# Moving merges, a residual add and one load within the fixed orders of a two-layer network on one core

## The chip, the cores and the metric

The kernel runs on one core of a Trainium2 chip. The metric is device time in microseconds of one launch. Engines are named as in the profile: PE (TensorE, matmuls; PEld its weight loads), DVE (VectorE), ACT (ScalarE), POOL (GpSimd) and SP (SyncE, which here only issues DMAs).

## The reference

The input x has 8 sequences of 128 tokens with 512 features, 1024 tokens in all, in fp32. Two blocks are added to it in turn:

- Block 1: a linear layer of 512 x 512 with 8 low-rank experts of rank 16 (router logits, top 2, softmax over them); on its output an "approximate" branch (an up and a gate projection to 128 features, powers 1 to 6 of the gate's distance to a point, each with its own 128 x 512 weights) plus a gated feed-forward layer of 1248 hidden features (silu(gate) * up, then down). x becomes x plus the sum.
- Block 2: a linear layer of 512 x 512 with bias and a low-rank term of rank 16, chosen per sequence from 32 slots; then a gated feed-forward layer of 1376 hidden features (w1 gate, w3 up, w2 down), each of its three matrices with a low-rank addition of rank 16 times 2.0. x becomes x plus the result.

```
x = x + attn(cond(x, ids))                       # block 1
h1 = x2 @ (w1 + 2 B1 A1)^T;  h3 = x2 @ (w3 + 2 B3 A3)^T
x = x + (silu(h1) * h3) @ (w2 + 2 B2 A2)^T       # block 2, x2 = cond2(x)
```

## The kernel before, in words

Features lie on the 128 partitions and tokens along the rows, in two halves of 512 tokens. Each fp32 operand is kept as two fp32r parts, "hi" (a rounded copy, made by ACT) and "lo" (the rest, a subtraction on DVE, line 773), and each product is three matmuls: lo x hi, hi x lo, hi x hi (`product`, lines 1281 to 1283, and `fast_product`, lines 1418 to 1420, on TensorE).

**Weights.** All large weights are cut into "pieces" of 128 x 512 values (256 KB), loaded by the SP queue in one fixed order into a ring of four slots of the tile `raw`. The list `SLOT` (lines 77 to 95) says which slot each piece takes. A piece is loaded when the piece that had its slot before has been split (`w_ready`, line 365).

**Feed-forward layers.** The hidden features are worked through in chunks of 128; layer 1 has 10 chunks (phases of 5 and 5), layer 2 has 11 (phases of 6 and 5). Most chunks take seven products of half size in place of eight (a Strassen-Winograd scheme): `fast_chunk` runs p6, p5, p2, p7, then a hook `after()`, then p1 of the next chunk, p3 and p4. p3 waits for DVE's `add_b` (line 971), p4 for DVE's `add_d` (line 975). `sums` (lines 943 to 948) makes the weights' sums on DVE. Chunks 0 and 1 of layer 2 are done as plain products (`classic`). After the first phase its down product runs in 10 or 12 half steps (`half_step`), with the down weights as "half pieces" in the two buffers of `DW`; their results are added to x by `pass_add` (line 1006), four adds for each of two passes. The second phase's down weights are "full pieces", used by `down` at the end.

**Merging low rank into weights.** In layer 2 the low-rank additions are put into the weights before these are split. TensorE computes the addition (`merge_up` for a chunk's gate and up pieces, four matmuls at line 1510; `merge_half`, two matmuls at line 1523; `merge_full`, one at line 1531), then DVE adds it to the raw piece (`merge_chunk` line 1020, `merge_piece` line 1025), then ACT and DVE split the piece. DVE counts these merges in `merged`, always in the order chunks 0 to 5, half pieces 0 to 5, chunks 6 to 10, full pieces 0 to 4. On TensorE each merge waits for an earlier count, which frees its bank. `merge_up(c)` also waits for `su_ready`: the stack SU, loaded by POOL into `su_raw` six times, two chunks each, copied by ACT (`su_hi`) and corrected by DVE (`su_lo`, line 1010).

**Order.** Each engine's instructions stand in one order, written out by hand, and each engine works strictly through its own; they meet through semaphores. There is no planner. The change moves calls inside these orders: on POOL the first su_raw load (line 384); on DVE `merge_half(4)` and `pass_add(1, 0)` (lines 1229, 1230) and the last merges (lines 1254 to 1266); on TensorE `merge_up(2)` (line 1618), `merge_up(6)` and `merge_up(7)` (lines 1638 to 1641) and the `merge_full` calls (lines 1648 to 1654). ACT's order stays: in chunk 10 of layer 2 it is full_hi(0), copy_bc, full_hi(1), the copy of G for chunk 9, copy_e, full_hi(2), silu, full_hi(3), silu, and so on (lines 748 to 758), where full_hi(j) waits until full piece j is merged.

Of the kernel before, what the change touches and what calls it, by code (L numbers as in the profile page):

```python
# [9 lines left out]
F32R = mybir.dt.float32r  # L10
# [68 lines left out]
for _s in range(2):  # L79
    for _ph, (_c0, _n) in enumerate(PHASES[_s]):  # L80
        for _i in range(_n):
            P_CHUNK[_s].append(len(SLOT))
            SLOT += [0, 1] if _i % 2 == 0 else [3, 2]
        if _ph == 0:
            P_HALF.append(len(SLOT))
            SLOT += [2, 3, 2, 3, 2] if _s == 0 else [0, 1, 2, 3, 2, 3]
        else:
            P_FULL.append(len(SLOT))
            SLOT += [2, 3, 0, 1, 2]
    if _s == 0:  # L90
        P_S13 = len(SLOT)
        P_S2 = P_S13 + 1
        P_W2 = P_S2 + 4
        SLOT += [3, 0, 1, 2, 3, 0, 1, 2, 3]
# [33 lines left out]
def build(nc, x, ids_b, slot_ids, small, pieces, lora_a, lora_b, stk_up, out):  # L128
    with ExitStack() as ctx:
        def sb(name, shape, dt=F32):  # L130
            return ctx.enter_context(nc.sbuf_tensor(name, shape, dt))
# [7 lines left out]
        HT_AT, G_AT = AT, AT + 14 * SLOT_BYTES  # L139
        sb("arena", [P, 26 * SLOT_BYTES // 4])  # L140
        HT = nc.alloc_sbuf_tensor_at("HT", [P, 7, 2, 2, N], F32R, offset=HT_AT)
# [9 lines left out]
        ga_raw = sb("ga_raw", [P, BATCH * KC * RANK])  # L151
        S13 = sb("S13", [KS, D], F32R)
        S2 = sb("S2", [KS, 4 * D], F32R)
        SU = sb("SU", [KS, 4 * P], F32R)
        su_raw = sb("su_raw", [KS, 4 * P])
        WR = sb("WR", [P, KC, 2, EXPERTS], F32R)
        sm = sb("sm", [P, S_COLS])
# [3 lines left out]
        slot_f = sb("slot_f", [1, 3, BATCH])  # L161
        slot_ok = sb("slot_ok", [1, BATCH], I32)
        warm = sb("warm", [P, P], BF16)
        unused = sb("unused", [P, 1])
        coef = sb("coef", [P, ORDERS])
        lang = sb("lang", [P, BATCH, EXPERTS])

        lg = sb("lg", [P, BATCH, EXPERTS])
# [42 lines left out]
        LOW2B = (4, 1)  # L211
        MERGEB = (6, 7, 6, 7, 0)
        BASE2 = ((5, 6, 7, 0), (2, 3, 4, 5))
# [161 lines left out]
        def _(pool):  # L375
            pool.dma_start(sm[:], small).then_inc(small_in, 16)
            pool.dma_start(idb[:], ids_b).then_inc(ids_in, 16)
            pool.dma_start(slot_i[:], slot_ids).then_inc(slots_in, 16)

            pool.wait_ge(slots_ok, 1)  # L380
            for b in range(BATCH):
                s = pool.value_load(slot_ok[0:1, b:b + 1], min_val=0, max_val=SLOTS - 1)
                pool.dma_start(ga_raw[:, b * KC * RANK:(b + 1) * KC * RANK], lora_a[s]).then_inc(lora_a_in, 16)
            pool.dma_start(su_raw[:], stk_up[0]).then_inc(su_in, 16)
            pool.wait_ge(t_ready, 4)
# [376 lines left out]
        def _(dve):  # L762
# [267 lines left out]
            def merge_full(j):  # L1030
                merge_piece(P_FULL[1] + j, MERGE_FULL + j, MERGEB[j])

# [194 lines left out]
            merge_half(3)  # L1227
            half_lo(1, 3)
            merge_half(4)
            pass_add(1, 0)  # L1230
            half_lo(1, 4)
# [17 lines left out]
            for c in range(7, 10):  # L1249
                steady(1, c)  # L1250
                if c < 9:
                    merge_chunk(c + 2)
                else:
                    merge_full(0)
                    merge_full(1)
                mul1(1, c)
            mul0(1, 9)
            full_lo(1, 0)
            g_lo(1, 9)
            add_b(1, 10)  # L1260
            merge_full(2)
            full_lo(1, 1)
            add_d(1, 10)
            merge_full(3)
            full_lo(1, 2)
            full_lo(1, 3)
# [11 lines left out]
        def _(pe):  # L1278
# [248 lines left out]
            def merge_full(j):  # L1527
                pe.wait_ge(merged, MERGE_FULL + max(j - 1, 0))
                if MERGEB[j] == BANK_E:
                    pe.wait_ge(copied_e, fast(1, 10) + 1)  # L1530
                pe.matmul(PB[MERGEB[j]], S2[:, chunk(6 + j)], S2[:, S2_B:S2_B + D], start=True, stop=True).then_inc(merge_done, 1)

# [82 lines left out]
            classic(0, 0, 0, base_ready, HALVES * KC + 4)  # L1615
            classic(0, 0, 1, low_mul, HALVES + 2)
            classic(0, 1, 0, base_ready, 3 * KC + 1)
            merge_up(2)
            classic(0, 1, 1, base_ready, 3 * KC + 2)
# [15 lines left out]
            for n in range(12):  # L1635
                if n in (2, 4, 6):
                    merge_half(2 + n // 2)
                if n == 7:
                    merge_up(6)
                if n == 9:  # L1640
                    merge_up(7)
                if n == 11:
                    p1(1, 6, pass_added, 8 + 2)
                half_step(1, n, ready[n // 6])
            fast_chunk(1, 6, lambda: merge_up(8), (pass_added, 8 + 5), (pass_added, 8 + 6))
            for c in range(7, 9):
                fast_chunk(1, c, lambda: merge_up(c + 2), next_free=(silu[0], unit(1, c - 1) + 1))
            def merge_two(j):
                merge_full(j)
                merge_full(j + 1)  # L1650

            fast_chunk(1, 9, lambda: merge_two(0), next_free=(silu[0], unit(1, 8) + 1))
            fast_chunk(1, 10, lambda: merge_two(2))
            merge_full(4)
            pe.wait_ge(merged, MERGE_FULL + 4)
# [99 lines left out]
```

## Time and profile before

| | us |
|---|---|
| median of 3 runs | 455.86 (455.78 to 455.97) |
| the profiled execution, its time | 455.78 |
| its span, first to last instruction | 454.1 |
| PE busy | 448.8 (99%), 2033 matmuls |
| PEld busy | 368.5 (81%) |
| DVE busy | 301.3 (66%) |
| ACT busy | 196.2 (43%) |
| POOL busy | 17.2 (4%) |
| mean granted TensorE clock | 1.000 |

Busy is the time in which an engine had an instruction under way. In a timeline row a matmul's duration overlaps the next one's, so the pace is read from start to start. A row with xN stands for N instructions in a row. What stands in brackets is the engine's idle time before it and what ended it; Lnnn is the line of the kernel, often a helper's.

### The profile page before, as it was taken

The numbers are of one execution on the slowest core, as the hardware profiler recorded it, in microseconds if no ns is written. First come the engines' busy times: TensorE is split into PE (matmuls) and PEld (weight loads), VectorE is DVE, ScalarE is ACT, GpSimd is POOL, SyncE is SP. The second block draws the span as 40 slices with busy tenths as digits, with TensorE's granted clock in tenths as the row PEclk, the third lists the DMA queues.
The fourth block names the chain that finished last, engine by engine and source line by source line (L and its number), as shares of the span: only waits on it lengthen the run. The fifth ranks groups of instructions, "written<-read, shape, count | busy, mean of one in ns | idle before, by whom it ended". The sixth has DMA issues, their size and how long they took to land.

```text
span 454.1 us, 5522 instructions
## 1 busy us (share of the span) xinstructions
PE 448.8 (99%) x2033; PEld 368.5 (81%) x2033; DVE 301.3 (66%) x455; ACT 196.2 (43%) x302; POOL 17.2 (4%) x37
## 2 busy tenths in 40 slices
PE   9999999999999999999999999999999999999997
PEld 7788888888887878887888888878878778888786
DVE  5756799677865356776676238988862567887631
ACT  6364442355563124655444437365541124664300
POOL 1004000240000000000000000000000000000000
PEclk9999999999999999999999999999999999999999
DMA  8406100122101321122530010222201122111022
GB/s 294 132 0 189 62 1 0 37 80 66 51 1 46 94 69 46 48 69 67 148 101 35 17 48 16 70 66 52 79 4 41 54 92 65 46 56 62 1 94 91
DMA packets 16266, 29.42 MB, mean 65 GB/s; under 512 B 2224, under 2 KB 2496, under 8 KB 16240
## 3 DMA queue, kind: packets, MB, share of 16 engines
q1 hardware_dynamic: 14976, 27.01, 18.9%
q0 software_dynamic: 1264, 2.07, 1.7%
q8 instruction: 16, 0.26, 0.2%
q14 instruction: 10, 0.08, 0.1%
HBM read 26.97 MB, written 2.10 MB: 64 GB/s over the span
## 4 chain that ended last, share of the span: by engine, by line
PE 97%; DVE 2%; issue 1%; ACT 0%; DVEq 0%
PE PS L1281 18%; PE PS L1282 18%; PE PS L1283 18%; PE PS L1418 13%; PE PS L1419 13%; PE PS L1420 13%; PE PS L1510 1%; PE PS L1344 1%; PE PS L1295 0%; PE PS L1569 0%; PE PS L1579 0%; PE PS L1580 0%; PE PS L1523 0%; PE PS L1293 0%; PE PS L1567 0%
## 5 line engine op out<-in xcount | busy, mean ns | idle before, releaser
L1418 PE MATMUL PS<-HT,WU 128*128 128x512 f32 x266 | 104.4, 392 | 1.4 <-PE PS L1283 0.6
L1419 PE MATMUL PS<-HT,WU 128*128 128x512 f32 x266 | 103.7, 390 | 0.0
L1420 PE MATMUL PS<-HT,WU 128*128 128x512 f32 x266 | 103.5, 389 | 0.0
L1418 PEld LDWEIGHTS PS<-HT,WU 128*128 128x128 f32 x266 | 49.9, 188 | 14.2 <-issue 1.4
L1420 PEld LDWEIGHTS PS<-HT,WU 128*128 128x128 f32 x266 | 49.9, 188 | 10.6
L1419 PEld LDWEIGHTS PS<-HT,WU 128*128 128x128 f32 x266 | 50.0, 188 | 10.0
L400 ACT ACTIVATE WU<-raw 128x256 fp32r<-128x256 f32 (+2 forms) x48 | 42.1, 884 | 26.2 <-DVE raw L948 8.7
L773 DVE TENSOR_TENSOR WU<-raw,WU 128x256 fp32r<-128x256 f32 (+2 forms) x49 | 48.5, 995 | 5.4 <-ACT WU L400 5.2
L400 ACT ACTIVATE PS<-PS 128x512 f32<-128x512 f32 x38 | 22.1, 582 | 67.1 <-PE PS L1420 67.0
L1282 PE MATMUL PS<-G,DW 128*128 128x512 f32 (+1 forms) x122 | 47.1, 386 | 0.0
L1281 PE MATMUL PS<-G,DW 128*128 128x512 f32 (+1 forms) x122 | 47.1, 386 | 0.0
L1283 PE MATMUL PS<-G,DW 128*128 128x512 f32 (+1 forms) x122 | 47.1, 386 | 0.0
L773 DVE TENSOR_TENSOR G<-T,G 128x1024 fp32r<-128x1024 f32 (+1 forms) x33 | 33.7, 1030 | 15.2 <-ACT G L400 14.7
L400 ACT ACTIVATE G<-T 128x1024 fp32r<-128x1024 f32 (+1 forms) x33 | 29.6, 902 | 19.3 <-DVE T L980 5.9
L1281 PE MATMUL PS<-G,WU 128*128 128x512 f32 (+1 forms) x99 | 37.9, 383 | 0.0
L1282 PE MATMUL PS<-G,WU 128*128 128x512 f32 (+1 forms) x99 | 37.9, 383 | 0.0
L1283 PE MATMUL PS<-G,WU 128*128 128x512 f32 (+1 forms) x99 | 37.9, 383 | 0.0
L549 ACT ACTIVATE T<-PS 128x512 f32<-128x512 f32 x42 | 24.9, 595 | 14.6 <-PE PS L1420 14.3
L773 DVE TENSOR_TENSOR DW<-raw,DW 128x512 fp32r<-128x512 f32 x17 | 11.6, 687 | 26.4 <-ACT DW L400 26.3
L1283 PEld LDWEIGHTS PS<-G,DW 128*128 128x128 f32 x122 | 22.9, 188 | 4.7
L1281 PEld LDWEIGHTS PS<-G,DW 128*128 128x128 f32 x122 | 22.9, 188 | 4.5
L1282 PEld LDWEIGHTS PS<-G,DW 128*128 128x128 f32 x122 | 22.9, 188 | 4.4
(171 smaller groups left out, 681.6 us busy)
## 6 DMA issues: line engine op xcount, KB each, us to landing
raw<-in_pieces SPq DMA_DIRECT2D x87, 256.0 KB, 2.7
X<-in_x SPq DMA_DIRECT2D x8, 256.0 KB, 5.2
out_x<-X SPq DMA_DIRECT2D x7, 256.0 KB, 2.0
su_raw<-in_stk_up POOLq DMA_DIRECT2D x6, 192.0 KB, 2.6
T<-in_lora_b POOLq DMA_DIRECT2D x16, 32.0 KB, 2.1
ga_raw<-in_lora_a POOLq DMA_DIRECT2D x8, 32.0 KB, 3.1
out_x<-X SPq DMA_DIRECT2D x2, 128.0 KB, 1.7
sm<-in_small POOLq DMA_DIRECT2D x1, 95.5 KB, 3.5
```

Of the source, the lines that this page charges most:

```text
L400: return nc.scalar.activation(o, i, ACT.Copy)
L549: nc.scalar.activation(T[:, h, :], PB[bank], ACT.Silu).then_inc(silu[h], 1)
L773: return V.tensor_tensor(dst, full, f32(hi), ALU.subtract)
L1281: pe.matmul(o, w[:, 1, cols], xx[:, 0, :], start=start, stop=False)
L1282: pe.matmul(o, w[:, 0, cols], xx[:, 1, :], start=False, stop=False)
L1283: return pe.matmul(o, w[:, 0, cols], xx[:, 0, :], start=False, stop=stop)
L1344: pe.matmul(PB[LOGITS[1]][:, 0:P], warm[:], warm[:], start=True, stop=True)
L1418: pe.matmul(bank, w[:, 1, cols], xx[:, 0, :], start=start and kc == 0, stop=False, skip_group_check=not start)
L1419: pe.matmul(bank, w[:, 0, cols], xx[:, 1, :], start=False, stop=False, skip_group_check=not start)
L1420: mm = pe.matmul(bank, w[:, 0, cols], xx[:, 0, :], start=False, stop=kc == 1, skip_group_check=not start)
L1510: mm = pe.matmul(bank, S13[:, chunk(d)], SU[:, c % 2 * 2 * P:(c % 2 + 1) * 2 * P], start=True, stop=True)
```

## The change

It does seven things:

1. Layer 1's half pieces 2 and 3 take ring slots 0 and 1 in place of 2 and 3 again.
2. The arena is 64 bytes per partition longer, and S13, S2, SU, su_raw are allocated after the small tensors; WR too changes its place.
3. POOL issues the first su_raw load before it waits for slots_ok.
4. DVE does pass_add(1, 0) before merge_half(4).
5. DVE's full merges: merge_full(1) leaves chunk 9 and comes behind the split of full piece 0; the split of piece 1 and merge_full(2) come before add_b(1, 10); the split of piece 2 and merge_full(3) come between add_b and add_d.
6. TensorE does merge_up(2) one classic block earlier, merge_up(6) and merge_up(7) one half step later; of the full merges only number 0 stays in chunk 9, and numbers 1 to 4 all stand in chunk 10 behind p7, before p3.
7. The table MERGEB is written out where it is used.

```diff
--- before.py
+++ after.py
@@ -83,7 +83,7 @@
             SLOT += [0, 1] if _i % 2 == 0 else [3, 2]
         if _ph == 0:
             P_HALF.append(len(SLOT))
-            SLOT += [2, 3, 2, 3, 2] if _s == 0 else [0, 1, 2, 3, 2, 3]
+            SLOT += [2, 3, 0, 1, 2] if _s == 0 else [0, 1, 2, 3, 2, 3]
         else:
             P_FULL.append(len(SLOT))
             SLOT += [2, 3, 0, 1, 2]
@@ -137,7 +137,7 @@
         AT = 16512
         SLOT_BYTES = 2 * N * 4
         HT_AT, G_AT = AT, AT + 14 * SLOT_BYTES
-        sb("arena", [P, 26 * SLOT_BYTES // 4])
+        sb("arena", [P, (26 * SLOT_BYTES + 64) // 4])
         HT = nc.alloc_sbuf_tensor_at("HT", [P, 7, 2, 2, N], F32R, offset=HT_AT)
         G = nc.alloc_sbuf_tensor_at("G", [P, 12, 2, N], F32R, offset=G_AT)
         HF = nc.alloc_sbuf_tensor_at("HF", [P, HALVES, KC, N], F32, offset=HT_AT + T2 * 2 * SLOT_BYTES)
@@ -149,21 +149,21 @@
         raw = sb("raw", [P, 6, N])
         T = sb("T", [P, 8, N])
         ga_raw = sb("ga_raw", [P, BATCH * KC * RANK])
-        S13 = sb("S13", [KS, D], F32R)
-        S2 = sb("S2", [KS, 4 * D], F32R)
-        SU = sb("SU", [KS, 4 * P], F32R)
-        su_raw = sb("su_raw", [KS, 4 * P])
-        WR = sb("WR", [P, KC, 2, EXPERTS], F32R)
         sm = sb("sm", [P, S_COLS])
         idb = sb("idb", [P, BATCH], I32)
         idf = sb("idf", [P, BATCH])
         slot_i = sb("slot_i", [1, BATCH], I32)
         slot_f = sb("slot_f", [1, 3, BATCH])
         slot_ok = sb("slot_ok", [1, BATCH], I32)
+        WR = sb("WR", [P, KC, 2, EXPERTS], F32R)
         warm = sb("warm", [P, P], BF16)
         unused = sb("unused", [P, 1])
         coef = sb("coef", [P, ORDERS])
         lang = sb("lang", [P, BATCH, EXPERTS])
+        S13 = sb("S13", [KS, D], F32R)
+        S2 = sb("S2", [KS, 4 * D], F32R)
+        SU = sb("SU", [KS, 4 * P], F32R)
+        su_raw = sb("su_raw", [KS, 4 * P])
 
         lg = sb("lg", [P, BATCH, EXPERTS])
         lg2 = sb("lg2", [P, BATCH, EXPERTS])
@@ -209,7 +209,6 @@
         CLASSB = (((0, 1), (2, 3)), ((4, 5), (0, 1)))
         DOWNB = ((4, 5, 6, 7), (0, 1, 2, 3))
         LOW2B = (4, 1)
-        MERGEB = (6, 7, 6, 7, 0)
         BASE2 = ((5, 6, 7, 0), (2, 3, 4, 5))
 
 
@@ -376,12 +375,12 @@
             pool.dma_start(sm[:], small).then_inc(small_in, 16)
             pool.dma_start(idb[:], ids_b).then_inc(ids_in, 16)
             pool.dma_start(slot_i[:], slot_ids).then_inc(slots_in, 16)
+            pool.dma_start(su_raw[:], stk_up[0]).then_inc(su_in, 16)
 
             pool.wait_ge(slots_ok, 1)
             for b in range(BATCH):
                 s = pool.value_load(slot_ok[0:1, b:b + 1], min_val=0, max_val=SLOTS - 1)
                 pool.dma_start(ga_raw[:, b * KC * RANK:(b + 1) * KC * RANK], lora_a[s]).then_inc(lora_a_in, 16)
-            pool.dma_start(su_raw[:], stk_up[0]).then_inc(su_in, 16)
             pool.wait_ge(t_ready, 4)
             for b in range(BATCH):
                 s = pool.value_load(slot_ok[0:1, b:b + 1], min_val=0, max_val=SLOTS - 1)
@@ -1028,7 +1027,7 @@
                 merge_piece(P_HALF[1] + q, MERGE_HALF + q, 7)
 
             def merge_full(j):
-                merge_piece(P_FULL[1] + j, MERGE_FULL + j, MERGEB[j])
+                merge_piece(P_FULL[1] + j, MERGE_FULL + j, (6, 7, 6, 7, 0)[j])
 
 
             for k in range(2):
@@ -1226,8 +1225,8 @@
             half_lo(1, 2)
             merge_half(3)
             half_lo(1, 3)
+            pass_add(1, 0)
             merge_half(4)
-            pass_add(1, 0)
             half_lo(1, 4)
             merge_half(5)
             half_lo(1, 5)
@@ -1252,17 +1251,17 @@
                     merge_chunk(c + 2)
                 else:
                     merge_full(0)
-                    merge_full(1)
                 mul1(1, c)
             mul0(1, 9)
             full_lo(1, 0)
+            merge_full(1)
+            full_lo(1, 1)
             g_lo(1, 9)
+            merge_full(2)
             add_b(1, 10)
-            merge_full(2)
-            full_lo(1, 1)
+            full_lo(1, 2)
+            merge_full(3)
             add_d(1, 10)
-            merge_full(3)
-            full_lo(1, 2)
             full_lo(1, 3)
             mul1(1, 10)
             mul0(1, 10)
@@ -1526,9 +1525,10 @@
 
             def merge_full(j):
                 pe.wait_ge(merged, MERGE_FULL + max(j - 1, 0))
-                if MERGEB[j] == BANK_E:
+                bank = (6, 7, 6, 7, 0)[j]
+                if bank == BANK_E:
                     pe.wait_ge(copied_e, fast(1, 10) + 1)
-                pe.matmul(PB[MERGEB[j]], S2[:, chunk(6 + j)], S2[:, S2_B:S2_B + D], start=True, stop=True).then_inc(merge_done, 1)
+                pe.matmul(PB[bank], S2[:, chunk(6 + j)], S2[:, S2_B:S2_B + D], start=True, stop=True).then_inc(merge_done, 1)
 
 
             p1(0, 0, res_added, 3)
@@ -1614,8 +1614,8 @@
 
             classic(0, 0, 0, base_ready, HALVES * KC + 4)
             classic(0, 0, 1, low_mul, HALVES + 2)
+            merge_up(2)
             classic(0, 1, 0, base_ready, 3 * KC + 1)
-            merge_up(2)
             classic(0, 1, 1, base_ready, 3 * KC + 2)
             classic(1, 0, 0, base_ready, 3 * KC + 3)
             classic(1, 0, 1, base_ready, 3 * KC + 4)
@@ -1635,9 +1635,9 @@
             for n in range(12):
                 if n in (2, 4, 6):
                     merge_half(2 + n // 2)
-                if n == 7:
+                if n == 8:
                     merge_up(6)
-                if n == 9:
+                if n == 10:
                     merge_up(7)
                 if n == 11:
                     p1(1, 6, pass_added, 8 + 2)
@@ -1645,13 +1645,13 @@
             fast_chunk(1, 6, lambda: merge_up(8), (pass_added, 8 + 5), (pass_added, 8 + 6))
             for c in range(7, 9):
                 fast_chunk(1, c, lambda: merge_up(c + 2), next_free=(silu[0], unit(1, c - 1) + 1))
-            def merge_two(j):
-                merge_full(j)
-                merge_full(j + 1)
-
-            fast_chunk(1, 9, lambda: merge_two(0), next_free=(silu[0], unit(1, 8) + 1))
-            fast_chunk(1, 10, lambda: merge_two(2))
-            merge_full(4)
+            fast_chunk(1, 9, lambda: merge_full(0), next_free=(silu[0], unit(1, 8) + 1))
+
+            def merge_rest():
+                for j in range(1, 5):
+                    merge_full(j)
+
+            fast_chunk(1, 10, merge_rest)
             pe.wait_ge(merged, MERGE_FULL + 4)
             for j in range(5):
                 down(1, 0, j, down2_done)
```

## Rows read from the trace of the kernel before

**Rows 1.** Page, section 1: busy us, share of the span, instructions, by engine.

```profile
PE 448.8 (99%) x2033; PEld 368.5 (81%) x2033; DVE 301.3 (66%) x455; ACT 196.2 (43%) x302; POOL 17.2 (4%) x37
```

**Rows 2.** Waits of TensorE: line, waited for, total us, times, longest.

```profile
PE PS L1418 <- PE PS L1283: 0.6, 2, 0.3
```

**Rows 3.** Timeline, layer 1, half pieces: start us, us, engine, line, operation [idle before].

```profile
151.61 0.64 ACT L400 ACTIVATE DW<-raw 128x512 fp32r<-128x512 f32 x1 [4.81 <-PE PS L1283]
...
158.32 0.42 DVE L943 TENSOR_TENSOR raw<-raw 128x256 f32<-128x256 f32 x1
```

**Rows 4.** DMA issues: out<-in, queue, count, KB each, median us to landing.

```profile
raw<-in_pieces SPq DMA_DIRECT2D x87, 256.0 KB, 2.7
```

**Rows 5.** Timeline, first 11 us, one row each of ScalarE, VectorE and TensorE.

```profile
7.74 0.63 ACT L400 ACTIVATE HT<-X 128x512 fp32r<-128x512 f32 x1 [0.57 <-DMA X<-in_x]
...
9.07 0.69 DVE L773 TENSOR_TENSOR G<-raw,G 128x512 fp32r<-128x512 f32 x1
...
10.07 0.40 PE L1281 MATMUL PS<-HT,G 128*128 128x512 f32 x1
```

**Rows 6.** Windows: us, busy us of PE, PEld, DVE, ACT, POOL, clock, DMA share, GB/s.

```profile
5.40:10.00 4.60, 4.60 (x21) 2.98 (x21) 3.23 (x7) 3.44 (x6) 0.00 (x0) 1.00 1.04 379
```

**Rows 7.** Tile WR: weight loads, duration in ns min/median/max, first and last start.

```profile
L1295 PEld LDWEIGHTS PS<-HT,WR x4: 94/94/96, 8.0 to 9.6; 128*16 128x16 f32 x4
```

**Rows 8.** Timeline of TensorE around merge_up(2) of layer 2.

```profile
279.00 0.39 PE L1281 MATMUL PS<-HT,WU 128*128 128x512 f32 x1
...
281.73 0.71 PE L1510 MATMUL PS<-SU,S 96*128 96x256 f32 x4
282.29 0.40 PE L1281 MATMUL PS<-HT,WU 128*128 128x512 f32 x1
```

**Rows 9.** Timeline of VectorE and ScalarE in the same stretch.

```profile
278.53 1.22 DVE L1020 SCALAR_TENSOR_TENSOR raw<-PS,raw 128x1024 f32<-128x1024 f32 x1
...
279.61 0.62 ACT L400 ACTIVATE SU<-su_raw 96x512 fp32r<-96x512 f32 x1
...
280.91 0.68 DVE L1010 TENSOR_TENSOR SU<-su_raw,SU 32x512 fp32r<-32x512 f32 x1
```

**Rows 10.** Timeline, layer 2's half passes: VectorE, then TensorE.

```profile
349.91 0.68 DVE L1025 SCALAR_TENSOR_TENSOR raw<-PS,raw 128x512 f32<-128x512 f32 x1
...
352.30 2.73 DVE L1006 TENSOR_TENSOR X<-PS,X 128x512 f32<-128x512 f32 x4 [1.71 <-PE PS L1283]
...
354.45 0.47 PE L1523 MATMUL PS<-S 96*128 96x256 f32 x2
...
363.48 0.74 PE L1510 MATMUL PS<-SU,S 96*128 96x256 f32 x4
```

**Rows 11.** Timeline of TensorE in chunk 10 of layer 2.

```profile
419.74 0.63 PE L1531 MATMUL PS<-S 96*128 96x512 f32 x2
420.21 0.39 PE L1418 MATMUL PS<-HT,WU 128*128 128x512 f32 x1
...
422.19 0.50 PE L1418 MATMUL PS<-HT,WU 128*128 128x512 f32 x1 [0.42 <-DVE T L975]
...
423.92 0.40 PE L1281 MATMUL PS<-G,DW 128*128 128x512 f32 x1
```

**Rows 12.** Timeline of ScalarE, then VectorE, in chunk 10 of layer 2.

```profile
416.41 0.62 ACT L400 ACTIVATE DW<-raw 128x512 fp32r<-128x512 f32 x1
416.94 1.05 ACT L400 ACTIVATE G<-T 128x1024 fp32r<-128x1024 f32 x1
...
418.02 1.23 DVE L773 TENSOR_TENSOR G<-T,G 128x1024 fp32r<-128x1024 f32 x1 [2.22 <-ACT G L400]
...
420.24 0.69 DVE L1025 SCALAR_TENSOR_TENSOR raw<-PS,raw 128x512 f32<-128x512 f32 x1 [0.39 <-PE PS L1531]
...
421.45 0.69 DVE L975 TENSOR_TENSOR T<-PS,T 128x512 f32<-128x512 f32 x1
```

**Rows 13.** Timeline of TensorE, its first row.

```profile
1.11 4.34 PE L1344 MATMUL PS<-warm 128*128 128x128 bf16 x39 [1.11 <-DVE warm L836]
```

## The prediction

> **What bounds the kernel now.** I read the engine totals first, then TensorE's own waits, then its timeline from start to start. TensorE is busy 448.8 of 454.1 us [rows 1], and no other engine is near that, so the end is set by TensorE: every 0.1 us in which it waits is 0.1 us of span, and every other engine matters only where TensorE waits for it. There is little of that. Behind its start it waits for its own pipeline to drain (0.6 us in two places) and once 0.42 us for the add at L975 [rows 2, 11]. In the timeline one 512-column matmul follows another every 0.227 us (279.00 to 281.73 holds 12 of them) [rows 8]. So the change has almost nothing to win here, some 1 us even if these waits fell away, and what has to be asked of each moved line is whether the operand that it waits for is there at its new, earlier place. TensorE's matmuls run in program order, so a matmul that waits holds all behind it.
>
> The sum is made against the profiled execution: span 454.1 us, time 455.78 us, so 1.7 us lie around the span. The median shown, 455.86, is 0.08 above that.
>
> **Edits that I price at nothing, or nearly.**
> Slots of layer 1's half pieces: pieces 2 and 3 now load into the slots of chunk 4 and arrive sooner. But ScalarE's copy of such a piece does not wait for a DMA, it waits for TensorE to finish reading the buffer two pieces before (4.81 us at 151.61 [rows 3]). Nothing gained. In return the second piece of chunk 5 (slot 1) may be loaded only once half piece 3 is split on VectorE, at about 152.3 + 0.7 = 153.0 instead of some 5 us earlier. A piece lands a median of 2.7 us after its issue [rows 4], so at about 155.8, and chunk 5's sums start at 158.32 [rows 3]: 2.5 us of cover. Were it gone, what came late would be p1 of chunk 5, one us for each us beyond the cover. Price 0.
> Placement: 64 bytes more in the arena move every later operand, and the stacks S13, S2, SU come after the small tensors. Slices of WR already start at multiples of 64 bytes that are not multiples of 128 (k is odd for two of four), and all four loads take 94 to 96 ns [rows 7]. I take 0; as a bound, 0.3 us either way.
> First load of su_raw: on POOL's queue it moves from behind the wait for slots_ok (about 35 us) to right behind three small loads (about 3 us). Nothing uses it before layer 2, so there is nothing to gain. It adds 192 KB to a stretch in which the DMA engines are full and move 379 GB/s [rows 6]: up to 0.5 us of delay for what shares them. ScalarE there waits for x (0.57 us at 7.74) and hands on with no gap; VectorE's split of the weight piece ends at 9.07 + 0.69 = 9.76, and TensorE uses it at 10.07 [rows 5]. So 0.3 us are covered, and at most 0.2 to 0.3 stay. Ends 0 and 0.5; I take 0.15, as part of the load will come after the x pieces.
> The merge counts, the banks and the functions' new form: no instruction more or less on TensorE.
>
> **merge_up(2) one product block earlier.** It stood behind classic(0,1,0) and ran at 281.73; its new place is at 279.00, where that block started [rows 8]. It waits for two things. The merge of chunk 1 on VectorE ends at 278.53 + 1.22 = 279.75. The split of SU (L1010) for q = 1 ends at 280.91 + 0.68 = 281.59 [rows 9], behind ScalarE's copy at 279.61. Neither hangs on TensorE's work after 279, so neither comes sooner. In the old place the wait was just over when TensorE got there. In the new one TensorE stands from 279.00 to about 281.65 with classic(0,1,0) queued behind, and that block starts after the merge's 0.56 us (281.73 to 282.29 [rows 8]), at 282.21, ends 12 x 0.228 later at 284.95, where the old kernel started classic(0,1,1) at 282.29. Loss: 284.95 - 282.29 = 2.66 us. VectorE is loaded without a break behind this and gets 2.66 us of slack, but the next wait of TensorE, near 304, is on a chain that starts with TensorE's own last classic block, so it moves along and gives nothing back. Bounds: 0 (if the split came first) and 2.9.
>
> **pass_add(1, 0) ahead of merge_half(4).** VectorE merged half piece 4 at 349.91, long before TensorE asked. Now the four residual adds stand ahead of it (352.30, 2.73 us, and they end with TensorE's last product of step 5), and TensorE's merge_half(5), at the head of step 6, waits until piece 4 is merged. The adds end at 355.03; the merge would start at about 354.96 and end 0.68 later, at 355.64, and TensorE would start at 355.69 instead of 354.45 [rows 10]: +1.24. Against it stands the move of merge_up(7) from step 9 to step 10: at 363.48 it took 0.12 us more than an undisturbed one (0.03 before it, and 0.09 between it and the next product), since it waited for chunk 6's merge [rows 10]; that goes. merge_up(6) waited for nothing. Chunk 6's merge is held by the split of half piece 5, which follows step 7 in both. Sum: +1.12. Bounds 0.9 and 1.4.
>
> **The last merges.** One merge matmul leaves chunk 9 (two took 419.74 to 420.21 in chunk 10, so 0.235 each [rows 11]), so chunk 10's first merge matmul starts at 419.74 - 0.235 = 419.50. It is now merge_full(1), and 2, 3 and 4 follow before p3. Number 3 needs piece 1 merged on VectorE, number 4 needs piece 2 merged, and VectorE has the split of piece 1 and g_lo(1, 9) between the two, both of which wait for ScalarE in its order. Step by step, with durations from [rows 12]:
> - VectorE merges 0.50 us after the matmul's start (419.74 to 420.24): 420.00 to 420.69. TensorE does number 3 at 420.74.
> - ScalarE, which stood at full_hi(1) for this merge, copies from 420.73; its next instruction starts 0.53 later (416.41 to 416.94), so the copy of G runs 421.26 to 422.31.
> - VectorE splits G from 422.34 (it started 0.03 after the copy before too), and merges piece 2 from 423.48 (1.23 us less the overlap of 0.09) to 424.17. Number 4 at 424.22.
> - add_b, one start later at 0.605 us (420.24 to 421.45 are two starts), 424.09 to 424.78: p3 at 424.83 instead of 420.21.
> - Then the split of piece 2 at 424.86 (behind ScalarE's 0.62 us copy from 424.21), merge of piece 3 at 425.47, add_d 426.08 to 426.77: p4 at 426.82 instead of 422.19 [rows 11]: +4.63.
> The old kernel had number 4 between p4 and the down product; that 0.24 is now in front. Net +4.39 at the start of the down products (423.92 before). Pieces 3 and 4 are then ready with more than 5 us in hand. The stall of 0.4 us that was there at 422.19 comes again in the same form (add_d behind two others). Bounds: 3.2, if ScalarE and VectorE overlap better, and 5.0.
>
> **Sum.** 0.15 + 2.66 + 1.12 + 4.39 = 8.32 us. 455.78 + 8.32 = 464.1; against the median 455.86, 464.2.
>
> **Rivals.**
> The clock falls. From 419.97 to 424.8 TensorE would do three short matmuls, and stands 3.2 us on end in it, which nothing in the old trace shows. In this trace the granted clock is 1.00 throughout, yet the 39 warm-up matmuls of 128 columns after the idle start take 4.34 us, 111 ns each [rows 13], against 57 ns for 128 columns at 0.227 per 512: half the rate, the 1.2 GHz level, for some 4.3 us. If the same stretch follows the stall in the tail, it costs half of that, 2.2 us: 466.4; with the 2.65 us stall near 280 doing so as well, 468.6. For it: the start of this trace. Against: no wait of this trace is followed by matmuls at that pace, and the stall in the tail is broken by matmuls. 0.25.
> The Trainium skill, TensorE: Matmul & The Clock Gate, the part on the HAM clock gate, says that an idle array falls back to 4 of 8 clock pulses and gets them back only after sustained work; by that rule the rival is the likely case and the time would be near 466.4. The first matmuls of this trace agree; no stall in it is long enough to try the rule in mid-kernel.
> One of the three stalls is absorbed: VectorE or ScalarE reach a merge sooner than the order of before lets me see, most likely in the tail, where I chained five steps. That takes 1 to 3 us off: about 462. 0.08.
> Not slower: VectorE's split of SU is not what held it but only followed, and the reordered tail takes the wait at 422.19 away instead of adding one. It decides at 279.00: if merge_up(2) starts there at once, the change costs nothing in that place; if in the tail each merge comes within 0.5 us of its matmul, the chain is 0.7 us shorter: 455.2. Against it stand two measured ends, 281.59 and the order of VectorE's program. 0.03.
>
> **How the numbers follow.** Forecast 0.64 (its own range 463.2 to 465.0), clock 0.25, absorbed 0.08, not slower 0.03. The range goes from 462.6, which takes in the lower bounds of two terms and some of the third rival, to 467.3, which takes in the clock's one case and the upper bounds. About 0.2 us tell a change of this kernel from none; slower 0.97, the same 0.01, faster 0.02.
>
> **What would show it.** In the changed trace: a wait of TensorE for SU L1010 of 2.4 to 2.7 us near 279; at the head of half step 6, a wait for L1025 of about 1.3 us; in the tail two waits for L1025 (0.8 and 3.2 us) and one for the add at L971; 0.23 us from start to start behind them (0.43 if the clock fell). I am wrong if merge_up(2) starts within 0.3 us of the block before, or if p3 of chunk 10 starts less than 3 us later than the products before it let it.

## The result

The changed kernel takes 477.10 us (median of 4 runs, 476.76 to 477.55) against 455.82 (455.72 to 455.97): ratio 1.0467, 95% interval 1.0449 to 1.0485. That is 21.3 us slower. The forecast was 464.2 with a range up to 467.3: the direction was right, the size was not, by 13 us. The profiled execution took 475.01 us (span 473.3) with a mean granted clock of 0.996; in the four timed ones that clock was 0.989, and they took 2 us more. Where the clock was low in these four is not recorded, only its mean.

The profile after, the page: the span, TensorE's busy time [rows 1] and its granted clock in 40 slices.

```profile
span 473.3 us, 5522 instructions
...
PE 459.9 (97%) x2033; PEld 368.7 (78%) x2033; DVE 302.6 (64%) x455; ACT 196.3 (41%) x302; POOL 17.2 (4%) x37
...
PEclk9999999999999999999999999999999999999899
```

TensorE has the same 2033 matmuls and is busy 11.1 us longer. The rest of the 19.2 us of span, 8.1 us, is idle time. TensorE's waits (columns as in [rows 2]); the lines are one lower than in the old file:

```profile
PE PS L1531 <- DVE raw L1024: 3.6, 2, 3.0
PE PS L1509 <- DVE SU L1009: 2.4, 1, 2.4
PE PS L1522 <- DVE raw L1024: 1.4, 1, 1.4
PE PS L1280 <- DVE G L772: 1.3, 2, 0.8
```

The first three are stalls that were forecast; the last, at the start, is 1.3 us where 0.15 was forecast. Their rows in TensorE's timeline, answering [rows 5, 8, 10, 11]:

```profile
11.31 0.47 PE L1280 MATMUL PS<-HT,G 128*128 128x512 f32 x1 [0.83 <-DVE G L772]
...
288.42 0.71 PE L1509 MATMUL PS<-SU,S 96*128 96x256 f32 x4 [2.43 <-DVE SU L1009]
...
366.67 0.51 PE L1522 MATMUL PS<-S 96*128 96x256 f32 x2 [1.38 <-DVE raw L1024]
...
434.35 0.50 PE L1531 MATMUL PS<-S 96*128 96x512 f32 x1 [0.62 <-DVE raw L1024]
...
437.82 0.80 PE L1531 MATMUL PS<-S 96*128 96x512 f32 x1 [2.97 <-DVE raw L1024]
438.43 0.79 PE L1417 MATMUL PS<-HT,WU 128*128 128x512 f32 x1
439.02 0.63 PE L1418 MATMUL PS<-HT,WU 128*128 128x512 f32 x1
439.45 0.63 PE L1419 MATMUL PS<-HT,WU 128*128 128x512 f32 x1
```

In the tail merge matmul 3 waits 0.6 us (0.8 forecast) and number 4 waits 2.97 (3.2 forecast), and p3 begins at 438.43. From there a matmul takes 0.43 us from start to start. The windows view (us of each engine, then granted clock, DMA share, GB/s) says why:

```profile
434.00:438.00 4.00, 0.67 (x2) 0.37 (x2) 3.05 (x5) 2.20 (x4) 0.00 (x0) 0.95 0.00 0
438.00:441.50 3.50, 3.50 (x9) 2.61 (x10) 2.96 (x5) 1.80 (x4) 0.00 (x0) 0.57 0.00 0
441.50:445.00 3.50, 3.50 (x16) 2.82 (x16) 1.86 (x3) 1.46 (x2) 0.00 (x0) 1.00 0.00 0
```

After the stall the granted clock is 0.57 over 3.5 us, that is mostly the 1.2 GHz level (0.50 of the full 2.4 GHz), and 1.00 again in the next window. The Trainium skill, TensorE: Matmul & The Clock Gate, Part 1, says that the array's clock gate halves the rate after an idle stretch; this trace agrees, with 0.43 against 0.23 us.

Waits and the slow stretch do not explain the extra busy time. The pace of ordinary matmuls does. This is a window in the middle of layer 1, where nothing waits in either kernel, first of the kernel before, then of the changed one. The count behind PE busy is what to read:

```profile
175.00:212.00 37.00, 37.00 (x165) 30.65 (x164) 26.89 (x39) 20.41 (x32) 0.00 (x0) 1.00 0.16 51
```

```profile
175.00:212.00 37.00, 37.00 (x160) 29.67 (x159) 26.50 (x40) 20.09 (x29) 0.00 (x0) 1.00 0.18 50
```

165 matmuls in 37 us have become 160. Start to start, between full-width matmuls with no gap, the mean is 0.2273 us before and 0.2333 after where the weights lie in WU and the moving operand in HT (about 880 pairs), 0.2267 and 0.2333 for weights in WU with G moving (279), 0.2273 and 0.2332 for weights in DW with G moving (351). It is 0.228 in both where the weights lie in G (133). The weights in the arena kept their pace, and those behind it, which the 64 bytes moved, lost 6 to 6.6 ns each. Over the 1510 pairs counted here that is 9.2 us.

### The profile page after: what moved, and what is told of

Its sections match the earlier page's. It is cut to its first block, busy times and chain, and to the rows that moved or that the text cites. A ratio compares the mean times of both kernels' runs of the same rounds, so it can differ in the third digit from the quotient of the medians.

```text
span 473.3 us, 5522 instructions
## 1 busy us (share of the span) xinstructions
PE 459.9 (97%) x2033; PEld 368.7 (78%) x2033; DVE 302.6 (64%) x455; ACT 196.3 (41%) x302; POOL 17.2 (4%) x37
## 4 chain that ended last, share of the span: by engine, by line
PE 92%; DVE 3%; ACT 2%; DMA 1%; issue 1%; SPq 0%; DVEq 0%; ACTq 0%
PE PS L1280 17%; PE PS L1281 17%; PE PS L1282 17%; PE PS L1417 13%; PE PS L1419 13%; PE PS L1418 13%; DMA raw<-in_pieces 1%; PE PS L1509 1%; DVE raw L1024 1%; ACT HT L667 1%; ACT HF L668 0%; DVE X L1005 0%; DVE HT L772 0%; PE PS L1569 0%; PE PS L1522 0%
## 5 line engine op out<-in xcount | busy, mean ns | idle before, releaser
L1417 PE MATMUL PS<-HT,WU 128*128 128x512 f32 x266 | 106.1, 399 | 0.8 <-PE PS L1282 0.6
L1418 PE MATMUL PS<-HT,WU 128*128 128x512 f32 x266 | 105.4, 396 | 0.0
L1419 PE MATMUL PS<-HT,WU 128*128 128x512 f32 x266 | 105.4, 396 | 0.0
L1281 PE MATMUL PS<-G,DW 128*128 128x512 f32 (+1 forms) x122 | 47.8, 392 | 0.0
L1282 PE MATMUL PS<-G,DW 128*128 128x512 f32 (+1 forms) x122 | 47.8, 392 | 0.0
L1280 PE MATMUL PS<-G,DW 128*128 128x512 f32 (+1 forms) x122 | 47.8, 392 | 0.0
L1281 PE MATMUL PS<-G,WU 128*128 128x512 f32 (+1 forms) x99 | 38.5, 389 | 0.0
L1280 PE MATMUL PS<-G,WU 128*128 128x512 f32 (+1 forms) x99 | 38.5, 389 | 0.0
L1282 PE MATMUL PS<-G,WU 128*128 128x512 f32 (+1 forms) x99 | 38.5, 389 | 0.0
L399 ACT ACTIVATE DW<-raw 128x512 fp32r<-128x512 f32 x17 | 10.7, 637 | 42.8 <-PE PS L1282 28.5
L1282 PEld LDWEIGHTS PS<-G,DW 128*128 128x128 f32 x122 | 22.9, 188 | 5.3
L1281 PEld LDWEIGHTS PS<-G,DW 128*128 128x128 f32 x122 | 23.0, 188 | 5.1
```

Of the source, the lines that this page charges most:

```text
L399: return nc.scalar.activation(o, i, ACT.Copy)
L1280: pe.matmul(o, w[:, 1, cols], xx[:, 0, :], start=start, stop=False)
L1281: pe.matmul(o, w[:, 0, cols], xx[:, 1, :], start=False, stop=False)
L1282: return pe.matmul(o, w[:, 0, cols], xx[:, 0, :], start=False, stop=stop)
L1417: pe.matmul(bank, w[:, 1, cols], xx[:, 0, :], start=start and kc == 0, stop=False, skip_group_check=not start)
L1418: pe.matmul(bank, w[:, 0, cols], xx[:, 1, :], start=False, stop=False, skip_group_check=not start)
```

## The experiments

Each time below is compared with runs of the kernel before that were timed beside it on the same chip: one run of 456.53 us for the first four kernels (32 and 64 bytes, every operand 64 bytes later, and the first run of the early load), and medians of 455.93, 455.83 and 456.13 for the others. Where no number of runs is given, the kernel was run once.

**The pad alone.**

```diff
-        sb("arena", [P, 26 * SLOT_BYTES // 4])
+        sb("arena", [P, (26 * SLOT_BYTES + 64) // 4])
```

> The kernel before with only 64 bytes more behind the arena, so that WU, DW and all later operands start 64 bytes later than a multiple of 128; HT and G stay. Placement theory (the rest of the loss is the place of the operands): a 512-column matmul whose weights lie in WU or DW goes from 0.2267 to 0.2333 us from start to start, some 1,600 of them give about 10.7 us, so 466 to 467 us; weights in G stay at 0.227. The x loads at the start may be slower too. Rival (the pace comes from the clock or from the changed order): 455.8, no change.

465.27 us, a span of 463.5 against 454.1: +9.4 us of span. (Against the single run of 456.53 beside it, which lies 0.7 above the other medians, it is +8.7.) The same window:

```profile
175.00:212.00 37.00, 37.00 (x160) 29.84 (x159) 25.52 (x38) 20.67 (x30) 0.00 (x0) 1.00 0.17 51
```

160 again. The order of the engines is the old one here and the granted clock is 1.00, so neither makes this part. It is not the duration of the weight loads either, which is what the prediction had looked at. The tile view of WU in this kernel (duration in ns min/median/max):

```profile
L1418 PEld LDWEIGHTS PS<-HT,WU x266: 186/188/192, 94.0 to 431.7; 128*128 128x128 f32 x133
```

188 ns, and the same row of the kernel before has 188 too. The load is as long as ever, the next matmul merely starts later.

**Every operand 64 bytes later.**

```diff
-        AT = 16512
+        sb("head", [P, 16])
+        AT = 16576
```

> The kernel before with 64 bytes ahead of the arena, and the arena's views moved with it: every operand starts 64 bytes later, HT and G too. If what counts is each operand's own place, all matmuls with 128 columns of weights take 0.233, about 12 us more: 468. If what counts is the distance between the weights' place and the moving operand's place, all are back at 0.227: 455.8 to 457.

455.67 us, span 454.0. The window is back at 165:

```profile
175.00:212.00 37.00, 37.00 (x165) 30.65 (x164) 26.98 (x39) 20.39 (x32) 0.00 (x0) 1.00 0.17 51
```

So an operand's own address does not matter: WU starts 64 bytes off here as it does with the pad alone. What matters is where the operands behind the arena lie relative to those in it. For most of the pairs that became slow this is the distance of the weights from the moving operand. It cannot be the whole rule: the 16 matmuls of lines 1579 and 1580, layer 2's low-rank term, have both operands behind the arena (weights DW, moving WU), so the pad leaves their distance as it was, and they became slower too. TensorE's timeline, first of the kernel before, then with the pad alone, from a first start to the seventh after it:

```profile
256.18 0.39 PE L1579 MATMUL PS<-WU,DW 128*128 128x512 f32 x1
...
257.76 0.39 PE L1580 MATMUL PS<-WU,DW 128*128 128x512 f32 x1
```

```profile
261.79 0.39 PE L1579 MATMUL PS<-WU,DW 128*128 128x512 f32 x1
...
263.41 0.40 PE L1580 MATMUL PS<-WU,DW 128*128 128x512 f32 x1
```

That is 1.58 / 7 = 0.226 us and 1.62 / 7 = 0.231. In 24 others with both operands there (weights WU, moving DW, from 87.17 to 92.38 before and from 88.74 to 94.00 with the pad) it is 5.21 / 23 = 0.227 and 5.26 / 23 = 0.229. What sets these few apart was not tried.

**Other distances.** The same edit as the first, with 32, 96, 128, 256 and 512 in place of 64.

> The kernel before with 32 bytes more behind the arena. Placement theory gives no number for 32: 0.227 (455.8) if only the half of 128 matters, 0.233 or more (466 and up) if anything off the 128 bytes costs. Faster than 455.8 if the distance of 0 was itself a bad one. Rival (no effect of place): 455.8.

> The kernel before with 96 bytes more behind the arena. By the runs with 32 and 64, any distance that is no multiple of 128 costs 6.6 ns a matmul: 465.1. Rival, only some distances do, and 96 is back at 0.2267: 455.8.

> The kernel before with 128 bytes more behind the arena. If only the distance modulo 128 bytes between weights and moving operand counts (0 fast; 32 and 64 slow so far): 0.2267 us from start to start, 455.8. If the period is longer: 0.2333 and 465.

> The kernel before with 256 bytes more behind the arena. Weights are read there at every multiple of 512 bytes against a moving operand at multiples of 2048, all at 0.2267 us, so a rule on the distance can only repeat every 512 or 256 bytes. If every 256: 455.8. If every 512: 0.233, 464.

> 512 bytes more behind the arena: by the same rule 0.2267 us and 455.8. If it is 464, distance alone isn't the rule.

| bytes added | us | matmuls in 175 to 212 us | us start to start, weights WU, moving HT |
|---|---|---|---|
| 0 | 455.8 | 165 | 0.2273 |
| 32 | 465.06 | 160 | 0.2333 |
| 64 | 465.27 | 160 | 0.2334 |
| 96 | 466.30 | 160 | 0.2343 |
| 128 | 463.98 | 161 | 0.2327 |
| 256 | 456.21 | 165 | 0.2273 |
| 512 | 456.46 | 165 | 0.2274 |

The windows of 128 and of 256:

```profile
175.00:212.00 37.00, 37.00 (x161) 29.96 (x161) 25.81 (x38) 20.09 (x29) 0.00 (x0) 1.00 0.18 56
```

```profile
175.00:212.00 37.00, 37.00 (x165) 30.63 (x164) 26.46 (x39) 20.39 (x32) 0.00 (x0) 1.00 0.19 51
```

A period of 128 bytes, one of the two cases expected, is ruled out. Without a pad the weights start at multiples of 512 bytes from the moving operand, so the bytes added are what the distance has beyond such a multiple. Fast are 0, 256 and 512, slow are 32, 64, 96 and 128; other pads were not tried. Why the chip does this is not shown by these runs.

**merge_up(2) alone.**

```diff
+            merge_up(2)
             classic(0, 1, 0, base_ready, 3 * KC + 1)
-            merge_up(2)
```

> The kernel before with only merge_up(2) moved ahead of classic(0, 1, 0) on TensorE. By the wait for the split of SU (2.43 us in the changed kernel): +2.6 us, 458.4 to 458.6. Rival, the slack that VectorE gets is given back later: +1 to +2, 457 to 458.

460.05 us, +4.1: both expected numbers were too low. The wait is the forecast one, and here the clock fell at it, which it did not do at this place in the profiled run of the changed kernel. TensorE's timeline, and then the windows:

```profile
281.84 1.19 PE L1510 MATMUL PS<-SU,S 96*128 96x256 f32 x4 [2.57 <-DVE SU L1010]
282.83 0.63 PE L1281 MATMUL PS<-HT,WU 128*128 128x512 f32 x1
283.25 0.63 PE L1282 MATMUL PS<-HT,WU 128*128 128x512 f32 x1
```

```profile
279.00:282.00 3.00, 0.43 (x3) 0.19 (x2) 2.94 (x4) 2.84 (x5) 0.02 (x1) 0.94 0.00 0
282.00:284.00 2.00, 2.00 (x7) 1.81 (x8) 2.00 (x3) 0.00 (x0) 0.51 (x1) 0.50 0.30 98
284.00:286.00 2.00, 2.00 (x8) 1.54 (x8) 2.00 (x4) 0.00 (x0) 0.00 (x0) 0.74 0.72 213
286.00:288.00 2.00, 2.00 (x11) 1.65 (x10) 2.00 (x2) 1.19 (x2) 0.00 (x0) 1.00 0.13 49
```

So the clock can fall at a wait of 2.57 us. It need not: the changed kernel without its 64 bytes (below) has a wait of 2.56 us at the same place, and TensorE's timeline shows the full pace behind it.

```profile
282.73 0.71 PE L1509 MATMUL PS<-SU,S 96*128 96x256 f32 x4 [2.56 <-DVE SU L1009]
283.27 0.40 PE L1280 MATMUL PS<-HT,WU 128*128 128x512 f32 x1
283.51 0.40 PE L1281 MATMUL PS<-HT,WU 128*128 128x512 f32 x1
```

The length of the wait alone does not decide it, and what does was not tried. In the run of merge_up(2) alone the slow stretch holds the merge's four matmuls and five more at 0.43.

**The same with the wait partly filled.**

```diff
+            pe.wait_ge(merged, merge_of(2))
+            for _ in range(28):
+                pe.matmul(PB[6][:, 0:P], warm[:], warm[:], start=True, stop=True)
+            merge_up(2)
             classic(0, 1, 0, base_ready, 3 * KC + 1)
-            merge_up(2)
```

> merge_up(2) moved as in the change, and ahead of it 28 small matmuls on zeros into a bank that is free then, after the wait for chunk 1's merge, so that TensorE is idle for some 0.8 us in place of 2.6 while it waits for the split of SU. If the idle stretch is what brought the clock down: granted clock 1.00, no matmul at 0.43 us, 458.4 to 458.7, 1.4 less than without them. If it comes anyway: 460.

458.15 us, +2.3. The wait for SU is as long, but TensorE's idle time is split into 0.64 and 0.19 us, and the clock stays:

```profile
279.48 1.74 PE L1619 MATMUL PS<-warm 128*128 128x128 bf16 x28 [0.64 <-DVE raw L1020]
281.41 0.71 PE L1510 MATMUL PS<-SU,S 96*128 96x256 f32 x4 [0.19 <-DVE SU L1010]
281.96 0.40 PE L1281 MATMUL PS<-HT,WU 128*128 128x512 f32 x1
282.19 0.40 PE L1282 MATMUL PS<-HT,WU 128*128 128x512 f32 x1
```

With work that produces nothing this run was 1.9 us faster than the one without it. The stall costs 2.3 to 2.6 us, the fall of the clock 1.5 to 1.9 more. Each kernel was seen once, and as an unfilled wait of 2.56 us passed without a fall too, it is not shown that the filling is what kept the clock up.

**The residual adds and the two merge_up calls alone.** VectorE's pass_add(1, 0) ahead of merge_half(4), and on TensorE `n == 7` and `n == 9` become 8 and 10.

> The kernel before with only pass_add(1, 0) ahead of merge_half(4) on VectorE and merge_up(6), merge_up(7) one half step later on TensorE. By the record's sum: +1.1 us, 457.0. If the later merges give back nothing: +1.25. Rival, chunk 6 becomes late through the later merge_up(6): +2 or more.

457.03 us, +1.1, and 1.38 us of wait at merge_half(5), where about 1.3 was forecast. The clock stays at 1.00.

**The last merges alone.** The diff's hunks on `merge_full` on TensorE and VectorE.

> The kernel before with only the full merges reordered on TensorE and VectorE. By the record's chain: +4.4 us without a fall of the clock, 460.3; with half rate for some 2.5 us behind the wait, +5.5 to +6.6, 461.4 to 462.4, and the granted clock of the span at 0.995 or less. If the clock falls further in timed runs, as the lower clock (0.989) of the changed kernel's timed runs points to, the timed median lies 1 to 2 us above the profiled run.

461.76 us (4 runs, 460.98 to 462.13), ratio 1.0126 [1.0109, 1.0142]: +5.8 us; granted clock 0.993 to 0.996. TensorE's timeline:

```profile
421.35 0.50 PE L1531 MATMUL PS<-S 96*128 96x512 f32 x1 [0.62 <-DVE raw L1025]
424.82 0.50 PE L1531 MATMUL PS<-S 96*128 96x512 f32 x1 [2.97 <-DVE raw L1025]
425.42 0.50 PE L1418 MATMUL PS<-HT,WU 128*128 128x512 f32 x1
```

p3 starts 5.21 us after its old start at 420.21 [rows 11], but this execution was 0.6 us late from its start on, so the chain is worth 4.6 as forecast. Nearly all of the 0.6 comes from the first 11 us, where nothing was changed: the matmul at 10.07 [rows 5] starts at 10.62 here. Behind p3 the clock fell: by the starts of the matmuls it costs 1.6 us there, and the stall of 0.4 us at p4 is no longer seen. How the +5.8 of the timed runs divides between the chain, the clock and the start was not recorded. That timed runs lie above the profiled one did not hold here: 461.76 against 461.75.

**The early load of su_raw.** One load moved on POOL, run once and then again ten times; and, in ten runs, the same with S13, S2, SU, su_raw (and WR) allocated behind the small tensors as in the change.

> The kernel before with only the first load of su_raw moved ahead of the wait for slots_ok. If this load is what made TensorE wait 0.3 and 1.0 us at 10 and 11 us in the changed kernel: 457.1. By the prediction on record: 456.0. If the slower loads of the start came from where X and raw lie instead: 455.8 to 456.0 here, and the waits show in the kernel with 64 bytes more.

> The early load alone, timed in rounds: 456.2 to 456.4 by its one run (0.48 us of wait at the second base product); 457.0 or more if that run was a lucky one and the load costs 1 us.

> The kernel before with S13, S2, SU and su_raw allocated behind the small tensors (32 bytes past a multiple of 128) and the first load of su_raw early; WU and DW stay in place. Start of TensorE at the second base product: 0.9 us of wait as in the changed kernel without its 64 bytes if where su_raw lies makes the load dearer, so 456.8; 0.5 us as with the early load alone: 456.3.

The single run took 456.25, no more than the 456.53 beside it. The ten took 456.75 against 456.13, ratio 1.0014 [1.0004, 1.0023], +0.6 us; with the stacks moved 457.03, ratio 1.0022 [1.0013, 1.0032], +0.9 us. The two intervals overlap, so whether su_raw's place adds anything stays open. In every profiled run with the early load the second weight piece comes late. ScalarE's timeline of the single run, then TensorE's:

```profile
8.96 0.63 ACT L400 ACTIVATE G<-raw 128x512 fp32r<-128x512 f32 x1 [0.79 <-DMA raw<-in_pieces]
```

```profile
10.46 0.47 PE L1281 MATMUL PS<-HT,G 128*128 128x512 f32 x1 [0.31 <-DVE G L773]
```

The profiled one of the ten is less clear. ScalarE's copy, then rows of TensorE's start:

```profile
9.57 0.63 ACT L400 ACTIVATE G<-raw 128x512 fp32r<-128x512 f32 x1 [1.20 <-DMA raw<-in_pieces]
```

```profile
5.96 0.63 PE L1282 MATMUL PS<-HT,G 128*128 128x512 f32 x1
6.38 0.63 PE L1283 MATMUL PS<-HT,G 128*128 128x512 f32 x1
...
10.60 0.40 PE L1295 MATMUL PS<-HT,WR 128*16 128x512 f32 x1
11.07 0.47 PE L1281 MATMUL PS<-HT,G 128*128 128x512 f32 x1
```

The piece comes 1.2 us later than the 8.40 of the kernel before, but TensorE, whose first matmuls ran at the low pace, was 0.76 us behind by then (10.60 against 9.84) and lost only 0.24 to the piece. How much of the +0.6 is the load and how much such a start is not separated.

**The changed kernel without the pad.** `(26 * SLOT_BYTES + 64) // 4` back to `26 * SLOT_BYTES // 4`.

> The changed kernel with the 64 bytes behind the arena taken out again, all else as changed (S13, S2, SU and su_raw then start 32 bytes past a multiple of 128). If the distance between WU or DW and the arena made 9.5 us of the loss: 477.1 - 9.5 = 467.6. If the new place of S13 and SU counts too, at most 0.4 us more. Rival, that slower matmuls also hid part of the waits: 468.5 or more.

467.44 us (4 runs, 467.15 to 468.87) against 455.93, ratio 1.0263 [1.0246, 1.0281]: 11.5 us slower than the kernel before, and 9.7 us less than the changed kernel, which was not timed beside it. The parts measured alone, 9.4 (pad) + 4.1 (merge_up(2)) + 1.1 (half passes) + 5.8 (last merges) + 0.9 (early load and stacks), make 21.3 us, and 21.3 were measured. That they meet so closely is partly luck. Three of the parts are single runs, and the parts without the pad make 11.9 where 11.5 were measured. The 4.1 holds a fall of the clock that neither profiled run of the whole change has at that place; in the tail this kernel pays more for it than the last merges alone, with 11 matmuls at 0.43 behind its stall:

```profile
429.82 0.79 PE L1417 MATMUL PS<-HT,WU 128*128 128x512 f32 x1
430.41 0.63 PE L1418 MATMUL PS<-HT,WU 128*128 128x512 f32 x1
...
434.68 0.63 PE L1419 MATMUL PS<-HT,WU 128*128 128x512 f32 x1
```

By the starts of the matmuls the low pace in the tail costs 1.2 us in the profiled run of the changed kernel, 1.6 in that of the last merges alone and 2.6 here. The new slots of layer 1's half pieces were not run alone; the sum leaves nothing for them that could be told from its scatter.

**A version that goes the other way.** On VectorE, add_d comes first where TensorE waits for it; g_lo of the chunk before, which nobody waits for soon, comes behind it; TensorE's nop that waits for the last product of a pass comes one product later, when that wait is over; merge_up(7) one half step later, as in the change.

```diff
             add_b(1, 10)
+            add_d(1, 10)
             merge_full(2)
             full_lo(1, 1)
-            add_d(1, 10)
...
             add_b(1, 5)
+            add_d(1, 5)
             merge_half(1)
-            add_d(1, 5)
...
-            g_lo(1, 1)
             su_lo(2)
...
             part2_lo(1, 3)
+            g_lo(1, 1)
...
-                        pe.wait_ge(pass_done, 8 * s + 4 * ph + 4)
-                        pe.nop().then_inc(half_read, 1)
+                        late.append(8 * s + 4 * ph + 4)
```

(The same for add_d and g_lo in chunks 4 and 9 of layer 1; where g_lo now follows add_d, mul1 also waits for g_ready; `late` is emptied behind the next product.)

> The kernel before with the opposite moves: on VectorE add_d comes ahead of merges and splits in chunk 5 and chunk 10 of layer 2, g_lo of the chunk before comes behind add_b and add_d in chunks 4 and 9 of layer 1 and chunk 2 of layer 2; merge_up(7) one half step later; TensorE's wait for the end of the last product of each pass is taken one product later. From the gaps of TensorE in the trace before: 0.7 (chunk 10) + 0.34 (chunk 5) + 0.6 (near 304) + 2 x 0.27 (layer 1) + 3 x 0.4 (pass ends) + 0.1: 3.4 us at most, 452.4; between 452.2 and 454 if some of them only hide others. Rival: the stalls come again elsewhere, 455 to 456.

452.45 us (4 runs, 452.21 to 452.72) against 455.83, ratio 0.9921 [0.9905, 0.9938]: 3.4 us faster than the kernel before, as the gaps had said. The moves were run together, so what each is worth is not shown. Of TensorE's waits in [rows 2] and the one at 422.19 in [rows 11] none is left:

```profile
PE PS L1347 <- DVE warm L836: 1.1, 1, 1.1
```

## Why the prediction was wrong, step by step

- **Placement, the step that failed.** It was a term of 0 with a bound of 0.3 us, drawn from the loads of WR, 94 to 96 ns at any 64-byte offset [rows 7]. It measured 9.4 us alone and 9.7 when taken out of the change. The row was true and the wrong one: a load's duration does not change with the place, the pace of the matmuls does, and it depends on how operands lie to each other and not on one of them. This step alone does not mend the forecast: without the 64 bytes the kernel takes 467.44, still 3.2 us over the forecast and 0.1 beyond the range. That rest is the clock, which the sum put at nothing, and the early load. There may have been a hint in the trace of before that I did not weigh. The matmuls on WR, whose slices start at distances of 0, 64, 128 and 192 bytes from the moving operand, run at (14.68 - 12.81) / 8 = 0.234 us, while the others run at 0.227. (These loads are also narrower, and with the pad alone the same eight take 1.85 us, 0.231 each, so the hint is no proof.) TensorE's timeline of the kernel before:

```profile
12.81 0.40 PE L1295 MATMUL PS<-G,WR 128*16 128x512 f32 x1
...
14.68 0.40 PE L1281 MATMUL PS<-HT,G 128*128 128x512 f32 x1
```

- **What there was to win.** Some 1 us, says the prediction, from TensorE's waits of 0.6 and 0.42 us. It leaves out a wait of 0.34 us near 304, and places that the view of waits does not list, as the start at 354.45 [rows 10], 0.54 us after the one before it. The version that goes the other way won 3.4 us. This did not touch the sum.
- **merge_up(2).** The stall was right (2.4 to 2.6 us of wait at 2.65 forecast, +2.3 when the clock stays). Alone it measured +4.1, since the clock fell at it in that run. The forecast had this only as the extra end of a rival.
- **pass_add(1, 0).** +1.12 forecast, +1.1 measured.
- **The last merges.** The chain of five steps held to 0.2 us (p3 +4.6). The edit measured +5.8 in place of +4.4; the clock fell behind it in the profiled run (1.6 us), and how much of the difference is the clock's in the timed ones is not recorded.
- **The early load.** 0.15 forecast with ends 0 and 0.5, 0.6 measured in ten runs. The forecast took 192 KB at 379 GB/s, 0.5 us, as the delay and 0.3 us as the cover. ScalarE's copy of the weight piece came at 8.40 in the kernel before, at 8.96 and 9.57 in the two profiled runs of the load alone, and at 9.81 in the changed kernel: the delay was 0.56 us once, as estimated, and 1.2 and 1.4 the other times. Why it is more than the bytes explain was not tried.
- **Slots of layer 1.** Priced at 0; the changed trace has no wait of TensorE in that place but the drain that was there before.
- **The rivals.** The clock rival, at 0.25, is what happened: behind the tail's stall in all three profiled runs that had it, for 1.2 to 2.6 us, and near 280 in one of the three that had that stall unfilled, for 1.5 to 1.9; the rule of the Trainium skill named beside it was the better guide than my argument that a stall broken by matmuls would be spared. Taken as certain it would have given 466.4 to 468.6; 467.44 is what the changed kernel measures without the pad. The other two rivals did not occur. The place of the operands was not among the rivals at all, though the diff had a pad in it that no instruction needs.

## What to carry to other kernels

Where TensorE sets the time, ask of every moved matmul whether its operand is there at the new place, and put the instructions that it waits for ahead of those that nobody awaits: moves of that kind, with merge_up(7) and TensorE's own wait at the end of a pass a little later, are together worth 3.4 us here, and the change's moves, without its 64 bytes, cost 11.5. A stall of 2.6 us can cost 1.5 to 1.9 us more than itself through the clock; here it did so in one run of three. Filling it with empty matmuls kept the clock in the one run tried, which is a reason to try it and not a proof that it pays. An edit of the memory map is an edit of the speed: compare the pace of plain matmuls, start to start, in a stretch where nothing waits, before looking at any wait.

## What the runs showed of the hardware

- In this kernel a 128 x 128 fp32r weight load with a 512-column matmul goes at 0.2267 to 0.2274 us from start to start when the weights (WU, DW) lie 0, 256 or 512 bytes beyond a multiple of 512 from the moving operand (HT, G), and at 0.2327 to 0.2343 us at 32, 64, 96 or 128 bytes. Moving all operands by 64 bytes changes nothing (455.67 us).
- The weight load's own duration, 188 ns, is the same at 0 and at 64 bytes.
- The granted clock fell to the 1.2 GHz level at a wait of 2.57 us in the one run of merge_up(2) alone, and not at one of 2.43 us in the profiled run of the changed kernel, nor at one of 2.56 us in that of the changed kernel without its 64 bytes; with 28 small matmuls inside the wait it stayed at 1.00 (one run). It fell in all three profiled runs with the tail's waits of 0.62 and 2.97 us, and 4, 7 and 11 of the matmuls behind them took 0.43 us from start to start.
- With a load of 192 KB issued into the busy first microseconds the kernel was 0.6 us slower (ten runs against 19), though nothing reads it for another 240 us.
